# Gate and up products of a mixture-of-experts unit made per 128 rows instead of per 256

**Profile.** The page is one execution under the profiler, slowest core; times in us unless marked ns, Lnnn a source line. Parts: engine busy times, 40 slices in busy tenths (PEclk is TensorE's granted clock), DMA queues, the critical chain, the costliest instruction groups (busy, mean ns, idle before and its releaser), DMA issues.

```text
span 335.4 us, 4743 instructions
## 1 busy us (share of the span) xinstructions
PE 298.1 (89%) x1413; PEld 234.0 (70%) x1414; DVE 253.4 (76%) x522; ACT 146.2 (44%) x220; POOL 214.8 (64%) x214
## 2 busy tenths in 40 slices
PE   0798999797999999999999999999999899979900
PEld 0434444344888888888888888888888688858800
DVE  2979899949779599597795995977959501567796
ACT  1891864224562734635528246355282232311131
POOL 3600299957767777778777777787777772444150
PEclk9999999999999999999999999999999999999975
DMA  7894000032565647655556566666465759949634
GB/s 236 277 409 209 1 0 1 2 125 88 155 204 166 208 147 221 220 185 162 183 170 238 167 205 167 209 199 217 133 215 158 215 195 334 311 181 311 221 127 155
DMA packets 31771, 61.46 MB, mean 183 GB/s; under 512 B 4668, under 2 KB 22077, under 8 KB 31616
## 3 DMA queue, kind: packets, MB, share of 16 engines
q10 hardware_dynamic: 6848, 21.26, 19.7%
q1 hardware_dynamic: 17408, 21.24, 18.6%
q0 software_dynamic: 7488, 18.63, 17.6%
HBM read 48.52 MB, written 14.42 MB: 188 GB/s over the span
## 4 chain that ended last, share of the span: by engine, by line
PE 64%; DVE 13%; POOL 10%; DMA 7%; issue 4%; ACT 1%; ACTq 1%; DVEq 0%; SPq 0%; POOLq 0%
PE ps L541 57%; POOL ohB L344 8%; PE ps L646 4%; DVE arena L983 2%; DMA rows<-wgu_in 2%; PE ps L551 2%; DMA wrou<-wrouT_in 1%; DMA rows<-y_rows 1%; DVE arena L1014 1%; DMA y_rows<-arena,e_idx 1%; POOL arena L362 1%; POOL y_rows L398 1%; DMA arena<-xn_rows,tok_idx 1%; DVE arena L761 1%; DVE rows L736 1%
## 5 line engine op out<-in xcount | busy, mean ns | idle before, releaser
L541 PE MATMUL ps<-arena,rows 128*128 128x256 f32 x624 | 141.3, 380 | 2.3 <-issue 2.3
L541 PEld LDWEIGHTS ps<-arena,rows 128*128 128x128 f32 x624 | 115.4, 190 | 17.0 <-issue 3.0
L362 POOL DMA_INDIRECT arena<-xn_rows,tok_idx x78 | 83.2, 1067 | 27.6 <-issue 21.0
L369 POOL DMA_INDIRECT y_rows<-arena,dst_idx x66 | 73.0, 1106 | 22.5 <-issue 19.2
L541 PE MATMUL ps<-wdn,arena 128*128 x312 | 73.8, 380 | 1.7 <-DVE arena L917 1.6
L917 DVE TENSOR_TENSOR arena<-arena,ps 128x512 f32<-128x512 f32 x39 | 26.3, 677 | 54.8 <-ACT arena L498 31.1
L541 PEld LDWEIGHTS ps<-wdn,arena 128*128 128x128 f32 x312 | 59.0, 190 | 10.7 <-issue 2.8
L503 ACT COPY arena<-ps 128x512 f32<-128x512 f32 x37 | 21.6, 585 | 78.0 <-PE ps L541 78.0
L344 POOL TENSOR_SCALAR ohB<-late 128x128 f16<-128x128 f32 x24 | 30.7, 1290 | 24.4 <-DVE late L822 24.4
L541 PE MATMUL ps<-arena 128*128 128x512 f32 x96 | 45.5, 606 | 0.4 <-DVE arena L761 0.4
L498 ACT ACTIVATE arena<-ps 128x512 f32<-128x512 f32 x39 | 23.5, 603 | 25.8 <-PE ps L541 25.6
(11 more groups left out here) (142 smaller groups left out, 318.5 us busy)
## 6 DMA issues: line engine op xcount, KB each, us to landing
rows<-wgu_in ACTq DMA_DIRECT2D x39, 512.0 KB, 3.6
wdn<-wd_in SPq DMA_DIRECT2D x1, 4096.0 KB, 14.0
rows<-y_rows SPq DMA_DIRECT2D x2, 2048.0 KB, 12.0
rT<-x_in SPq DMA_DIRECT2D x4, 512.0 KB, 6.1
xn_rows<-rT SPq DMA_DIRECT2D x4, 512.0 KB, 3.6
kT<-x_in SPq DMA_DIRECT2D x8, 256.0 KB, 4.8
rows<-y_rows SPq DMA_DIRECT2D x4, 512.0 KB, 6.1
rows<-y_rows SPq DMA_DIRECT2D x8, 256.0 KB, 5.0
```

The lines of the kernel that those rows point to most:

```text
L362: pool.indirect_dma_start(out=xg[i % XG][:, j, :], out_offset=None, in_=xn_rows, in_offset=bass.IndirectOffsetOnAxis(ap=tok_idx[:, 2 * i + ...
L369: pool.indirect_dma_start(out=y_rows, in_=ysb[:, par, j, :], in_offset=None, out_offset=bass.IndirectOffsetOnAxis(ap=idx[:, n + j:n + j + ...
L541: ins = nc.tensor.matmul(dst, lhsT(c), rhs(c), start=(c == 0), stop=(c == C - 1))
```

**Old kernel.**

| what | value |
|---|---|
| time, median of 3 | 338.79 us (337.26, 339.52, 338.79) |
| span of the profiled execution, first to last instruction | 335.4 us |
| its mean granted TensorE clock | 0.982 |
| PE busy (matrix passes) | 298.1 us, 89%, 1413 passes |
| PEld busy (weight loads) | 234.0 us, 70%, 1414 loads |
| VectorE busy | 253.4 us, 76% |
| ScalarE busy | 146.2 us, 44% |
| GpSimd busy | 214.8 us, 64% |
| DMA | 61.46 MB, mean 183 GB/s |
| chain that ended last | PE 64%, VectorE 13%, GpSimd 10%, DMA 7% |

**Computes.**

```python
xn = layernorm(x)
s  = rwkv(xn)                       # projections k, v, r; a scan over 512 steps; output projection
probs = softmax(xn @ w_router.T); top_w, top_e = top_k(probs, 4)   # then top_w is normalised
for e in range(16):
    coeff = sum(where(top_e == e, top_w, 0))
    h = silu(xn @ w_gate[e]) * (xn @ w_up[e])
    out += coeff[:, None] * (h @ w_down[e])
return x + s * silu(out)
```

**Modification.** Each gate or up product of a 256-row unit is made as two products of 128 rows. The outer loop is over the two halves `a` of the rows, so the four weight pieces of a gate (or up) are loaded once for each half. The PSUM banks, the semaphores and the order of gate and up stay; each increment comes after the last product of its half, as before.

```diff
                 for half, free, done in ((0, sg_ready, gate_psum), (1, h_ready, up_psum)):
                     wait(pe, free, i - 1)
-                    for h in range(C):
-                        at_n = half * D + h * P
-                        ins = product(ps[:, B_G + 2 * par + half, h * UNIT:(h + 1) * UNIT],
-                                      lambda c: wgu[:, par, c, at_n:at_n + P],
-                                      lambda c: xTg[:, par, c, :])
+                    for a in range(2):
+                        for h in range(C):
+                            at_n = half * D + h * P
+                            ins = product(ps[:, B_G + 2 * par + half, h * UNIT + a * P:h * UNIT + (a + 1) * P],
+                                          lambda c: wgu[:, par, c, at_n:at_n + P],
+                                          lambda c: xTg[:, par, c, a * P:(a + 1) * P])
                     ins.then_inc(done, 1)
```

**After the run.** Run time went up by 1.3%.

| | before | after |
|---|---|---|
| time, median of 7 | 339.52 us (337.26 to 340.79) | 344.09 us (341.13 to 347.65) |
| ratio of the times | | 1.0129, 95% interval 1.0086 to 1.0171 |
| profiled execution: its time; its span | span 335.4 us | 342.67 us; span 340.7 us |
| PE, passes and busy time | 1413, 298.1 us | 2037, 301.9 us |
| PEld, loads and busy time | 1414, 234.0 us | 2038, 255.4 us |

The kernel became slower by 1.3%, about 4.6 us by the medians; the interval lies above 1, with its lower end just under 1%. (One of the seven executions after, of 347.65 us, was disturbed and stays out of the ratio; the median of the other six is 343.38 us.)

What follows compares the result with a forecast made beforehand. TensorE was taken to set the pace: 32 pairs at 0.112 us make 3.58 us, 0.13 us more per unit, 5 us over 39 units on top of 339.52 us, so 344 us, range 339.5 to 354.

Steps and rivals of the forecast that it cites:

- 0.13 us more: Gate and up passes of a unit: 3.58 us in place of 3.45 us, 5 us in all over 39 units.
- the loss would land on the end one for one: Mid-loop waits are TensorE passes alone, so added time reaches the end almost one for one, in each of 39 units.
- 0.112 us: Time taken for each pair of a load and a half-width gate or up pass; 32 make 3.58 us a unit.
- 0.110 us: Low pair time, from four transposes taking 0.44 us in a unit; the change would then cost 2.6 us in all.
- 0.117 us: High pair time, from eight other transposes taking 1.09 us, less 0.27 us for the last, over seven steps.
- the forecast's 11 us for 0.117: Total loss over the unit loop if each gate or up pair took 0.117 us.
- two loads back to back: Two weight loads take 0.30 us, one 190 ns, so one follows another after 0.11 us, equal to a half-width pass.
- loads might overlap only in part: Gate and up loads overlap passes only partly, say 0.13 us a pair, costing 27 us; chance one in ten.
- Within 1%: Loads hide fully, pairs take 0.110 us, part of 2.6 us falls in transfer waits: 340.5 us; outcome's chance 0.35.

**Why the prediction was right, and where it was loose.**

**What was forecast and what came.** 344 us with a range of 339.5 to 354 was forecast, and 344.09 us was measured against 339.52 before (ratio 1.0129, interval 1.0086 to 1.0171). The gate and up products of a unit were forecast to take 0.13 us more; they took 0.12 us more (3.45 to 3.57 us).

**The main cause.** At 256 rows a pass started every 0.216 us, and the load for the next pass, which in a series of loads and passes can't follow the load before it in under 0.1117 us, was covered with time to spare. At 128 rows the pass by itself needs 0.109 us, so the load ends last and the pair of a load and its pass runs at 0.1117 us. Three measurements carry this. With passes of 64 rows the pairs stayed at 0.1117 us from the second pass on, and the kernel took 489.94 us (about 12.5 us of it, by estimate, from 25 us at half clock): the load has a floor, and no narrower pass gets below it. With 160 and 96 rows, the same number of loads and the same columns, the kernel took 356.9 us beside 338.22 before: the narrow passes stand at the floor, 0.111 us apart, while the wide ones take 0.135 us. And with half the weight columns loaded, passes of 128 rows followed each other after 0.109 us. That edit halved the output rows of a pass too, but the four transposes of a unit, which write all 128 and whose loads are recorded at 141 ns, also start (0.60 - 0.273) / 3 = 0.109 us apart. So it is the full load that sets the pace.

**What the 0.12 us is made of.** At the pace with the lighter load, 32 x 0.1091 = 3.49 us, 0.04 us above the 3.45 us of before: that is the price of 16 more passes, about 2.5 ns each. The other 32 x (0.1117 - 0.1091) = 0.08 us come with the full load. So roughly a third of the loss is the number of passes and two thirds are loads that no longer hide. The split hangs on differences of 2 to 3 ns a pass. One end stays open: with the lighter gate and up loads, the first two (full) loads of a down product started 0.107 us apart, so a full load in a series of pairs takes some 0.005 us more than there, and nothing measured shows why.

**That the loss would land on the end one for one.** Right: the chain in mid-loop (200 to 222 us) is passes alone before and after. The loop grew by 4.67 us, close to 39 times 0.12 us, and the time by 4.57 us by the medians. TensorE's own waits in the loop took next to none of it up: they were 4.0 us before and 4.3 us after.

**Where a step was loose.** The size 0.112 us was chosen between 0.110 us, the transposes' pace, and 0.117 us, read from eight early transposes by taking off 0.27 us for the last one and sharing the rest among seven steps. That upper value was a misreading. Without the first of the eight, the row of the kernel before is

```profile
17.79 0.93 PE L551 MATMUL ps<-ident,rT 128*128 128x128 f32 x7
```

so the first step, from 17.62 us, took 0.17 us, as the first load of the eight started together with its pass (both at 17.62 us), and the others took (0.93 - 0.27) / 6 = 0.11 us, the pace of the transposes in the loop. The eight show no slower pair, they have the lighter load as well, and in the changed kernel the pairs run at 0.1117 us; the forecast's 11 us for 0.117 had no support. That 0.112 us lay so near the measured value is thus in part luck, as no row gave it. The other step was sound: that two loads back to back follow each other after 0.30 - 0.19 = 0.11 us came close to the floor of 0.1117 us that 64 rows then showed. That loads might overlap only in part, 27 us at one chance in ten, didn't occur. "Within 1%" at 0.35 was a fair rival, as the interval begins at 0.9%.

**A pass and a load by themselves.** A pass of 256 columns here takes 0.216 us, 518 cycles at 2.4 GHz, so a float32 column is counted as two cycles here. The Trainium skill, TensorE: Matmul & The Clock Gate, Back-to-back issue gap, gives a lone pass at full clock N / 2.4 + 2.5 ns; with N = 512 and 256 that makes, as an estimate from the page, 215.8 and 109.2 ns. The trace agrees: 216 ns before, and 109.1 ns where the load was light. The Trainium skill, TensorE: Matmul & The Clock Gate, LDWEIGHTS (loading the stationary operand), gives columns / 1.2, so as an estimate 107 ns for 128 columns. The two loads 0.107 us apart agree; the floor measured in a series of pairs, 111.7 ns, is a little above.

**What to carry to other kernels.**

Compare, for each pass, its own streaming time with the time in which one load can follow another (here 0.1117 us for 128 float32 columns, far less than the 190 ns that a load is recorded as): in these runs, with passes of 64 to 256 columns, the pair costs the longer of the two, pass by pass. Halving the moving operand was nearly free down to that balance and then cost a whole load for each further pass: 1.3% at 128 rows, but 489.94 against 339.75 us at 64. Splits should be even, since time to spare in one pass didn't help the next; this was measured with groups of eight passes of one width, and not with wide and narrow passes in turn.

**What the hardware showed that was not expected.**

- Time was lost where loads of different widths meet. With gate and up loads of 64 columns beside down loads and transposes of 128, the weight side idled 0.17 us at each change, where in the changed kernel, with loads of one size, the next load runs 0.11 us ahead; two changes a unit made the unit 6.00 us against 5.74 us, and the kernel 350.73 us although its passes ran faster. In the kernel before, loads of 16 columns behind transposes with 128 have the same idle time:

```profile
18.64 0.11 PEld L541 LDWEIGHTS ps<-arena,wrou 128*16 128x16 f32 x2 [0.17 <-issue]
```

  That it is the number of columns, and not something that changes with it, such as the output rows, isn't shown.
- Loads of 128 full rows and columns ran beside passes on the same array nearly all the time: after the change, between 82 and 309 us, loads are busy for 212.31 us and passes for 222.67 of 227 us (busy time of PE, PEld, DVE, ACT, POOL, then granted clock, DMA share, GB/s):

```profile
82.00:309.00 227.00, 222.67 (x1705) 212.31 (x1704) 162.82 (x243) 100.50 (x141) 162.32 (x149) 1.00 0.61 194
```

  The Trainium skill, TensorE: Matmul & The Clock Gate, The mechanism, says in its list of what overlaps that a load overlaps passes in flight only where the row group differs, and above that list that a load into the background weight buffer is pulled ahead too. Loads and passes of all 128 rows have no different row groups, so the trace doesn't agree with the list, and the measurement decides; it is in line with what stands above the list, but which buffer a load went to isn't shown.
- With 64 rows the granted clock fell to 0.50 from about 85 to 110 us, after a stretch (60 to 85 us) in which TensorE was busy 19.95 of 25 us and had been granted 0.99; it came back in the same kind of work. Neither the kernel before nor the changed one shows such a fall at that place.
